# First edge stage of a two-layer graph network: which engine makes which scalar pairs, where the gathers stand, and over how many rounds the vector pairs are summed

## What was changed

GpSimd makes four scalar pairs (the first four of the sum) instead of six, and makes them for the next group at the end of its step; DVE makes the other twelve. GpSimd starts all eight gathers at the head of its step. The 12 vector pairs are summed over all eight rounds instead of the first six. The ring of `e_ps_y` grows from three banks to four: the bank comes from `e_ps_m`, whose two uses move to the two banks of the ring. The weights of a round wait for one weighing less, and of the two sums of a round the second is done in the round after.

```diff
--- before.py
+++ after.py
@@ -567,7 +567,7 @@
 
     NG = NT // TPG
     GE = TPG * P
-    SS, VV = "PDDPDDPDDPDDPDPD", "PDPPDPPDPPDP"
+    SS, VV = "PPPPDDDDDDDDDDDD", "PDPPDPPDPPDP"
     BOTH = SS + VV
     OF = {e: [q for q, x in enumerate(BOTH) if x == e] for e in "DP"}
     NS = {e: SS.count(e) for e in "DP"}
@@ -577,7 +577,7 @@
     OUT_AFTER = {2: 0, 4: 1, 7: 2, 9: 3}
     TURN_AFTER = {10: 0, 11: 1, 12: 2, 13: 3}
     MSG_AT, P1_USED_AT, P2_AT, ADD_AT = 1, 2, 3, 4
-    VV_AT = {a: (2 * a, 2 * a + 1) for a in range(6)}
+    VV_AT = {0: (0, 1), 1: (2,), 2: (3, 4), 3: (5,), 4: (6, 7), 5: (8,), 6: (9, 10), 7: (11,)}
 
     RING = [("out", 0), ("out", 1), ("out", 2), ("out", 3), ("turn", 0), ("turn", 1), ("turn", 2), ("turn", 3), ("msg", 0)]
 
@@ -597,6 +597,10 @@
         if isinstance(c, int):
             return ring_at(c, kind, k) % 2
         return ring_at(2 + b, kind, k) % 2
+
+    def vector_bank(c, b, rest):
+
+        return (ring_bank(c, b, "msg", 0) + 1 - rest) % 2
 
     ZW = N * AGW // NP // NT
     ag_v = [DR[n][0:N, :].rearrange("n d -> (n d)").rearrange("(p f) -> p f", p=NP) for n in ("agg", "agg_odd")]
@@ -628,8 +632,8 @@
         put = sb("e0_put", [P, TPG], I32)
         zero = sb("e0_zero", [NP, ZW])
         ps_ring = [pb(f"e0_ps_ring{k}") for k in range(2)]
-        ps_y = [pb(f"e0_ps_y{k}") for k in range(3)]
-        ps_m, ps_u, ps_r = pb("e0_ps_m"), pb("e0_ps_u"), pb("e0_ps_r")
+        ps_y = [pb(f"e0_ps_y{k}") for k in range(4)]
+        ps_u, ps_r = pb("e0_ps_u"), pb("e0_ps_r")
 
         gathered = [sem(f"e0_gathered{b}") for b in range(2)]
         (rows_loaded, attr_loaded, ends_copied, put_copied, vec_copied, ring_made, ring_freed, scaled, p1_made, p1_used,
@@ -831,15 +835,13 @@
                                             total[:, j, :], None, compute_op=ALU.add).then_inc(added, 16)
 
                 def step(o, c, n, n2):
-                    if c:
-                        for q in range(len(SS)):
-                            if SS[q] == "P":
-                                pairs_scalar(*c, q)
+                    if n2:
+                        indices(*n2)
+                        for j in range(TPG):
+                            gather(*n2, j)
                     if o:
                         targets(*o)
                         scatter(*o, 0)
-                    if n2:
-                        indices(*n2)
                     j = 0
                     for q in range(len(VV)):
                         if VV[q] == "P":
@@ -848,11 +850,9 @@
                             j += 1
                             if o and j in (2, 4, 6):
                                 scatter(*o, j // 2)
-                            if n2 and j in (3, 5):
-                                gather(*n2, j // 2 - 1)
-                    for j in range(2, TPG):
-                        if n2:
-                            gather(*n2, j)
+                    for q in range(len(SS)):
+                        if n and SS[q] == "P":
+                            pairs_scalar(*n, q)
 
                 nc.gpsimd.memset(total[:, :, :], 0.0).then_inc(zeroed, 1)
                 pool.wait_ge(zeroed, 2)
@@ -893,17 +893,17 @@
 
                 def turn_message(c, b):
                     dve.wait_ge(p1_made, c + 1)
-                    nc.vector.tensor_tensor(turn_v[:, :], ps_m[0:VD, 0:GE], dirs[:, :], ALU.mult).then_inc(p1_used, 1)
+                    nc.vector.tensor_tensor(turn_v[:, :], ps_ring[vector_bank(c, b, 0)][0:VD, 0:GE], dirs[:, :], ALU.mult).then_inc(p1_used, 1)
 
                 def add_message(c, b):
                     dve.wait_ge(p2_made, c + 1)
-                    nc.vector.tensor_tensor(aT_v[:, :], ps_m[0:VD, 0:GE], turn_v[:, :], ALU.add).then_inc(msg_made, 1)
+                    nc.vector.tensor_tensor(aT_v[:, :], ps_ring[vector_bank(c, b, 1)][0:VD, 0:GE], turn_v[:, :], ALU.add).then_inc(msg_made, 1)
 
                 def weigh(c, b, y):
 
                     dve.wait_ge(y_made, 16 * c + y + 1)
                     wait_for(dve, y_summed, 16 * c + max(0, y - 2), MOST)
-                    a, w = y // 2, ps_y[y % 3][:, 0:GE]
+                    a, w = y // 2, ps_y[y % 4][:, 0:GE]
                     by = a_v[:, :, a // 2, :] if y % 2 == 0 else x_v[:, :, a // 4, :]
                     nc.vector.tensor_tensor(prod[y % 3][:, :, :], bcast(w, 1, 3), by, ALU.mult).then_inc(y_used, 1)
 
@@ -1021,6 +1021,9 @@
                 def turn(c, b, k):
                     if k == 0:
                         pe.wait_ge(vec_copied, c + 1)
+                    if k < 2:
+
+                        wait_for(pe, (p1_used, msg_made)[k], c, NG)
                     x = free_in(c, b, "turn", k)
                     waits_alone(pe, T)
                     for j in range(TPG):
@@ -1039,22 +1042,23 @@
                     nc.tensor.matmul(x[S0:2 * S0, 0:GE], ws[:, S0:2 * S0], hT_s[:, :], start=False, stop=False)
                     nc.tensor.matmul(x[S0:2 * S0, 0:GE], wv[:, 0:S0], dir_v[:, :], start=False, stop=True).then_inc(ring_made, 1)
 
-                    wait_for(pe, msg_made, c, NG)
-                    nc.tensor.matmul(ps_m[0:VD, 0:GE], ws[:, 2 * S0:2 * S0 + VD], hT_s[:, :], start=True,
+                    pe.wait_ge(ring_freed, ring_at(c, "msg", 0))
+                    nc.tensor.matmul(ps_ring[vector_bank(c, b, 0)][0:VD, 0:GE], ws[:, 2 * S0:2 * S0 + VD], hT_s[:, :], start=True,
                                      stop=True).then_inc(p1_made, 1)
 
                 def message_rest(c, b):
                     pe.wait_ge(p1_used, c + 1)
-                    wv = T["w_msg_v"]
-                    nc.tensor.matmul(ps_m[0:VD, 0:GE], wv[:, S0:S0 + VD], far_v[:, :], start=True, stop=False)
-                    nc.tensor.matmul(ps_m[0:VD, 0:GE], wv[:, S0 + VD:S0 + 2 * VD], hT_v[:, :], start=False,
+                    pe.wait_ge(ring_freed, ring_at(c, "msg", 0) + 1)
+                    x, wv = ps_ring[vector_bank(c, b, 1)], T["w_msg_v"]
+                    nc.tensor.matmul(x[0:VD, 0:GE], wv[:, S0:S0 + VD], far_v[:, :], start=True, stop=False)
+                    nc.tensor.matmul(x[0:VD, 0:GE], wv[:, S0 + VD:S0 + 2 * VD], hT_v[:, :], start=False,
                                      stop=True).then_inc(p2_made, 1)
 
                 def vector_weights(c, b, a):
 
-                    wait_for(pe, y_used, 16 * c + max(0, 2 * a - 1), MOST)
+                    wait_for(pe, y_used, 16 * c + 2 * a - 2, MOST)
                     for y, part in ((2 * a, slice(0, S0)), (2 * a + 1, slice(S0, 2 * S0))):
-                        nc.tensor.matmul(ps_y[y % 3][:, 0:GE], T["w_vec"][part, a, :], sT[b][part, :], start=True,
+                        nc.tensor.matmul(ps_y[y % 4][:, 0:GE], T["w_vec"][part, a, :], sT[b][part, :], start=True,
                                          stop=True).then_inc(y_made, 1)
 
                 def sum_vector(c, b, y):
@@ -1074,6 +1078,7 @@
                     if k == 0:
                         pe.wait_ge(u_copied, c + 1)
                         pe.wait_ge(r_copied, c + 1)
+                    wait_for(pe, (p1_used, msg_made)[k], c + 2, NG)
                     x = free_in(c, b, "out", k)
                     for j in range(2):
                         at = (2 * k + j) * P
@@ -1117,8 +1122,11 @@
                         if n and a == P2_AT:
                             message_rest(*n)
                         if c:
+                            if a:
+                                sum_vector(*c, 2 * a - 1)
                             sum_vector(*c, 2 * a)
-                            sum_vector(*c, 2 * a + 1)
+                    if c:
+                        sum_vector(*c, 15)
 
                 pipeline(pe, step)
 
```

## What the kernel has to compute

```python
xj = node_features[col]
s, v = xj[:, :64], xj[:, 64:].reshape(e, 32, 3)
m0 = s @ Wm_ss * dist * INV8 + jnp.einsum('eui,ei->eu', v, r_vec) @ Wm_vv * (INV_SQRT3 * INV_SQRT32)
m1 = (s @ Wm_sv)[:, :, None] * r_vec[:, None, :] * INV8 + jnp.einsum('eui,uw->ewi', v, Wm_vs) * dist[:, :, None] * INV_SQRT32
...
agg = jax.ops.segment_sum(msg, row, num_segments=n)          # a0: scalars, a1: vectors
u0 = jnp.einsum('nu,nv,uvw->nw', xs, a0, Wu_ss) * INV64 + jnp.einsum('nui,nvi,uvw->nw', xv, a1, Wu_vv) * (INV_SQRT3 * INV32)
u1 = jnp.einsum('nu,nvi,uvw->nwi', xs, a1, Wu_sv) * INV_SQRT2048 + jnp.einsum('nui,nv,uvw->nwi', xv, a0, Wu_vs) * INV_SQRT2048
```

## The kernel as it stood

| | before |
|---|---|
| median of 3 executions | 5597.5 us (5586.79 to 5606.14) |
| profiled execution, its span | 5608.36 us, 5606.6 us |
| busy, whole program | PE 4741.8, DVE 3729.4, POOL 3875.5, ACT 1495.7 us |
| 1700 to 2200 us, inside the stage | PE 449.11, DVE 352.58, POOL 381.01 us of 500; granted TensorE clock 0.95; DMA share 0.65 |
| two copies of the finished scalar sums, one step apart | at 2052.6 and 2124.2 us |
| POOL scalar pair, vector pair (mean) | 2366, 2786 ns |
| DVE scalar pair, vector pair, weighing (mean) | 1501, 1527, 1709 ns |

### One profiled run, no edit

How to read it: one execution, slowest core, us unless ns; L and a number is a source line. 1 busy time by engine, 2 the same in 40 slices (tenths; PEclk the granted TensorE clock), 3 DMA queues, 4 the chain that set the end, 5 groups by cost and what they waited for, 6 DMA issues and landing times. The chain is left out here.

```text
span 5606.6 us, 76843 instructions
## 1 busy us (share of the span) xinstructions
PE 4741.8 (85%) x23337; PEld 2180.6 (39%) x23337; DVE 3729.4 (67%) x5965; ACT 1495.7 (27%) x3216; POOL 3875.5 (69%) x2151
## 2 busy tenths in 40 slices
PE   4886888888888888888988888899857777776999
PEld 3663222222222222222222222222226666675666
DVE  4885767776677767776777777776654444454887
ACT  4553000000000000000000000000016666663776
POOL 1224777777777777777777777777657777774666
PEclk9887999999999999999999999999978777787999
DMA  6886656666666666666666666666533333335886
GB/s 189 290 291 199 168 147 157 160 159 162 161 163 151 162 162 163 164 163 161 159 162 163 164 163 158 160 153 158 140 75 60 62 62 61 60 54 176 308 308 234
DMA packets 620052, 897.80 MB, mean 160 GB/s; under 512 B 211382, under 2 KB 563297, under 8 KB 619966
## 3 DMA queue, kind: packets, MB, share of 16 engines
q1 hardware_dynamic: 402063, 809.96, 50.7%
q0 software_dynamic: 214400, 85.00, 10.5%
q10 hardware_dynamic: 3503, 1.79, 0.1%
HBM read 653.65 MB, written 241.31 MB: 160 GB/s over the span
## 5 line engine op out<-in xcount | busy, mean ns | idle before, releaser
L815 POOL TENSOR_TENSOR e_duoP<-e_x_v,e_a_v 128x1000 f32<-128x1000 f32 x400 | 1070.9, 2786 | 41.3 <-PE e_ps_u L1017 23.6
L807 POOL TENSOR_TENSOR e_duoP<-e_x_s,e_a_s 128x1000 f32<-128x1000 f32 x300 | 705.4, 2366 | 487.5 <-PE e_ps_u L1017 470.9
L1017 PE MATMUL e_ps_u<-e_duoD,t_w_pair 128*64 128x500 f32 x2800 | 793.4, 647 | 129.2 <-DVE e_duoD L875 129.2
L875 DVE TENSOR_TENSOR e_duoD<-e_x_s,e_a_s 128x1000 f32<-128x1000 f32 x500 | 729.5, 1501 | 188.0 <-PE e_ps_u L1017 180.0
L1017 PE MATMUL e_ps_u<-e_duoP,t_w_pair 128*64 128x500 f32 x2800 | 761.9, 636 | 11.8 <-POOL e_duoP L807 11.8
L908 DVE TENSOR_TENSOR e_prod<-e_ps_y,e_x_v 128x1500 f32<-128x1500 f32 x400 | 683.6, 1709 | 120.9 <-PE e_ps_r L1068 120.9
L830 POOL DMA_INDIRECT x<-e_total,e_put x200 | 505.8, 2529 | 279.2 <-issue 232.2
L908 DVE TENSOR_TENSOR e_prod<-e_ps_y,e_a_v 128x1500 f32<-128x1500 f32 x400 | 683.2, 1708 | 6.1 <-PE e_ps_y L1057 2.7
L1057 PE MATMUL e_ps_y<-e_sT,t_w_vec 64*128 64x500 f32 x1600 | 451.0, 641 | 225.3 <-DVE e_prod L908 225.3
L1068 PE MATMUL e_ps_r<-e_prod,t_sum_a 128*32 128x500 f32 x2400 | 407.0, 584 | 29.4 <-DVE e_prod L908 29.4
L1068 PE MATMUL e_ps_r<-e_prod,t_sum_x 128*32 128x500 f32 x2400 | 416.3, 596 | 0.0
(11 more groups left out here) (200 smaller groups left out, 8248.2 us busy)
## 6 DMA issues: line engine op xcount, KB each, us to landing
e_a_v<-a_v SPq DMA_DIRECT2D x600, 250.0 KB, 6.3
e_a_s<-a_s SPq DMA_DIRECT2D x400, 250.0 KB
e_x_v<-x_v SPq DMA_DIRECT2D x300, 250.0 KB, 4.9
e_x_s<-x_s SPq DMA_DIRECT2D x200, 250.0 KB
n_pre<-agg SPq DMA_DIRECT2D x49, 768.0 KB, 6.5
n_odd<-agg_odd SPq DMA_DIRECT2D x49, 768.0 KB, 7.5
agg<-e_zero SPq DMA_DIRECT2D x200, 187.5 KB, 6.4
agg_odd<-e_zero SPq DMA_DIRECT2D x200, 187.5 KB, 8.1
```

Of the source, the lines that this page charges most:

```text
L807: nc.gpsimd.tensor_tensor(out[:, :, :], bcast(x_s[:, k, :], 1, 2), a_s[:, 2 * m:2 * m + 2, :], ALU.mult).then_inc(made_p, 1)
L815: nc.gpsimd.tensor_tensor(out[:, :, :], bcast(x_v[:, i, k, :], 1, 2), a_v[:, i, 2 * m:2 * m + 2, :], ALU.mult).then_inc(made_p, 1)
L875: nc.vector.tensor_tensor(out[:, :, :], bcast(x_s[:, k, :], 1, 2), a_s[:, 2 * m:2 * m + 2, :], ALU.mult).then_inc(made_d, 1)
L1017: ins = nc.tensor.matmul(ps_u[half, 0:GE], T["w_pair"][:, first + n, :], x[:, n, :], start=(q == 0), stop=(q == len(BOTH) - 1))
```

## Forecast, written ahead of the run

TensorE was taken to bound the first edge stage: 60.6 us per step without waits and dip, plus 1.8 us of waits, about 62.4 instead of 71.6; 9.2 us x 50 steps = 460 us gained, so 5140 us, range 5040 to 5320.

## Timing with the edit

The edit saved 4.1% of the run time.

| | after | ratio to before, interval |
|---|---|---|
| median of 4 executions | 5368.1 us (5353.39 to 5391.63) | 0.959 [0.9566, 0.9614] |

The change gains 231 us against 5599.5 us, the median of four executions of the kernel before; that is half of the 460 us forecast, and the time lies outside the range. Two copies of finished scalar sums now stand at 2026.57 and 2093.86 us: a step takes 67.3 us instead of 71.6.

What follows compares the result with a forecast made beforehand.

Steps and rivals of the forecast that it cites:

- TensorE bounds the stage and its old waits would go: First edge stage: TensorE is busy 449 of 500 us; the change attacks all three of its waits, 7.4 us per step.
- 1.8 us per step left for waits around the message and the first weighings: First edge stage: waits still expected after the change, 1.8 us in a step of about 62.4 us.
- The fall of the clock, 3.6 us per step, would go: Head of the scalar part: lower granted clock behind a 2.16 us wait, stage mean 0.95, costs 3.6 us per step.
- POOL's chain as a limit: POOL's work per step: gathers, adds, pairs and copies make about 56 us, the nearest limit.
- gathers ahead of its pairs as the way to lose: POOL's step head: some 16 us ahead of vector pairs could make TensorE wait: 73 us step, 5670 us; chance slower 0.05.
- The floor of some 60.6 us per step: First edge stage: a step without TensorE's waits and the clock's dip would take about 60.6 us instead of 71.6.

## Review

### Why the gain was half of what was forecast

The main cause: the change removed the waits it was meant to remove, and then two of POOL's vector pairs and a late load of edge attributes (`e_dist`) stopped DVE at one and the same place, the scaling of the next group's message. So TensorE got a new wait of 3.6 us per step and kept its fall of the clock. With the load issued earlier and two POOL pairs per step cut to 4 of 500 columns, the kernel took 5164 us instead of 5368; with the load alone moved 5354, with the pairs alone cut 5274. Each cause hid the other: 14 us (no more than the runs scatter) and 95 us alone, 204 us together. The ratios to the kernel before, which was run again beside these, say the same: 0.959 for the change, 0.956 with the load moved, 0.943 with the pairs cut, 0.922 with both.

- *TensorE bounds the stage and its old waits would go: right.* Before, TensorE waited 7.4 us per step of 71.6 us: for weighings ahead of new weights, for DVE's scalar pairs, for weighed products. After, the first two are gone and the third takes 0.65 us per step. DVE's twelve scalar pairs even became quicker, 1215 ns instead of 1501, since POOL makes no pairs while they run: of the 309 recorded in the kernel before from 1200 to 3400 us, the 94 that overlapped a POOL pair took 2.07 us on average, the others 1.19 us. The meeting that cost the forecast its gain could be read there.
- *1.8 us per step left for waits around the message and the first weighings: the step that failed.* TensorE waits 4.3 us per step of 67.3 us: 119.0 + 21.5 us over 2200 us, or 32.7 steps. 3.6 us of it is new, for DVE's first vector pair, which stands behind DVE's scaling of the next message. With the clock's loss told below, the forecast's own sum then comes out: its 60.6 us without waits and dip, 4.3 us of waits and 2.7 us of clock make 67.6 us, against 67.3 measured.
- *Why the scaling was late, first: POOL.* With the attribute load issued ahead of the other loads, the scaling (`e_hT_s` times `e_dist`, both in SBUF) started at once and took 5.2 us in every step recorded from 700 to 3700 us, against 0.67 us in the kernel before; it ended with two POOL pairs that had started 0.65 us earlier. With those two pairs cut short it took 0.67 us. In the kernel after, POOL's pairs start at 2116.20 us, and ACT's copy that frees the scaling ends at 2116.7; in 25 of 33 steps the scaling, once its load had landed, still took 0.9 us or more and ended 0.54 us after POOL's second pair. Before, the pairs ended at 2085.3 and the scaling started at 2085.5: they missed each other by 0.2 us in every step of the stage. The forecast counted POOL's time only as a chain of its own, not as time in which DVE stands.
- *Why, second: a load.* The attribute tile is issued behind the reload of the vector tiles and the clearing of two tables. The last vector pair of DVE now falls in the seventh round instead of the sixth, so the reload, which waits for it, starts 7.2 us ahead of the scalar part instead of 11.9; and that part is shorter. The tile is issued 12.1 us into the scalar part instead of 8.8 and lands 11.2 us later (median) instead of 7.4. That is at 23.3 us, when the scaling could start at 19.4 us. With the two POOL pairs alone cut short, DVE still waited 6.4 us per step for this load and TensorE 2.3 us behind it. The forecast did not look at this load, because in the kernel before nothing waited for it. There, moving it forward changed nothing (ratio 0.9995).
- *The fall of the clock, 3.6 us per step, would go: wrong, and for the same reason.* Before, it followed the wait at the head of the scalar part; after, it follows the new wait, where four matmuls of a pair take 1.94 us instead of 1.01 (granted clock 0.50). The granted clock was 0.96, which still costs 4% of 67.3 us, 2.7 us per step. With the load moved and the two POOL pairs cut short it was 0.99 to 1.00 from 1200 to 3200 us.
- *POOL's chain as a limit, and gathers ahead of its pairs as the way to lose: wrong place.* In the kernel after, no wait of TensorE for POOL's pairs is listed from 1200 to 3400 us. With the gathers put back among the pairs the kernel took 5406 us, slightly more than with them first.
- *The floor of some 60.6 us per step: not refuted.* With the load moved and the two POOL pairs cut short the step was 63.6 us, with 2.2 us of waits left in it, 1.4 of them from a third collision, of POOL's scalar pairs with a vector pair of DVE.

The collision moved with POOL's pairs. With the vector pairs summed in six rounds again, the load was early, but POOL's pairs fell on DVE's last two scalar pairs (7.32 us for both, instead of 2.4) and in 11 of 33 steps on the scaling too (6.0 us), and the time stayed at 5361 us.

The Trainium skill, page "SBUF — State Buffer", section "Who interferes with whom", says that a DVE instruction with two SBUF inputs contends with a GpSimd instruction that reads SBUF, and that one with at most one SBUF input, outside the 2-port modes, does not. The same page of the Trainium skill, section "SBUF: two separate sides", says that the one that starts first has the shared ports for its whole instruction and that the other blocks fully. The traces agree: with the load moved, the scaling with two SBUF inputs took 5.2 us beside POOL's pairs instead of 0.67 us, while the weighing, which has one input in PSUM, took 1.70 to 1.72 us throughout in the kernels before and after, though most weighings ran beside a POOL pair (491 of 521 in the kernel after, from 1200 to 3400 us).

### What to carry to other kernels

When work is split between GpSimd and VectorE, put their operations from SBUF on one common time line: while one runs such an operation, the other's time is not its own. A rearrangement that shortens one part moves every such meeting, so a kernel can get new collisions by being made faster. And where two causes end at almost the same moment, the profile may name only one, and removing it may gain nothing, as here (14 us): look whether the operation behind it has become longer, and remove both before a theory is dropped.

### What the runs showed of the hardware that was not expected

- A waiting DVE operation is let in between two POOL operations that follow each other in some cases and not in others. With the load alone moved, the scaling stood through both pairs in all 32 steps recorded from 1200 to 3400 us (5.20 us beside 5.31 us), and with the pairs cut short one vector pair took 7.00 us beside the rest of three POOL pairs (7.59 us). With the gathers back in their old places it stood through the first pair alone, in all 32 steps (2.47 us beside 5.60 us), and a later scaling stood through the second (2.77 us). What decides it was not tested.
- It works the other way too. In the kernel before, a POOL vector pair that started at 2086.76 us, among DVE's scalings and its pair, took 3.88 us, against 2.3 us undisturbed. POOL's durations are rough in this profile, but two POOL pairs cut to 4 of 500 columns show the same: together they took 2.55 us beside DVE's scalings and pair, and ended just behind that pair.
- The stall shows in the profile as a longer operation, not as a wait. Where a load is late as well, the time up to its landing is booked on the load (224.6 us in 33 steps in the kernel after), and only the rest lengthens the operation.
